# Transposed rows kept in memory between two stages, a merged last gate/up block, and one more step of lag in a projection pipeline

**Profile.** The page is one execution under the profiler, slowest core; times in us unless marked ns, Lnnn a source line. Parts: engine busy times, 40 slices in busy tenths (PEclk is TensorE's granted clock), DMA queues, the critical chain, the costliest instruction groups (busy, mean ns, idle before and its releaser), DMA issues. The chain is left out here.

```text
span 2158.6 us, 31747 instructions
## 1 busy us (share of the span) xinstructions
PE 1987.6 (92%) x10127; PEld 845.3 (39%) x10127; DVE 934.0 (43%) x2376; ACT 1399.8 (65%) x1944; POOL 284.9 (13%) x321
## 2 busy tenths in 40 slices
PE   6879999999999976777699999999999999999998
PEld 3545655655655643444122222222222222222237
DVE  7857878878878845776113331240000000000003
ACT  2433333333333313667699999999999999999962
POOL 1002303303303312444100000001000000000000
PEclk9989999999999989999799999999999999999999
DMA  9000000000000000233311011011011011001005
GB/s 271 1 0 1 1 0 0 0 0 0 0 0 0 0 8 20 91 115 101 96 31 31 16 31 30 16 31 49 17 30 30 15 30 30 18 26 30 15 1 166
DMA packets 59482, 72.56 MB, mean 34 GB/s; under 512 B 12830, under 2 KB 50888, under 8 KB 59400
## 3 DMA queue, kind: packets, MB, share of 16 engines
q1 hardware_dynamic: 54728, 69.91, 10.6%
q0 software_dynamic: 576, 1.57, 0.2%
q10 hardware_dynamic: 4096, 0.02, 0.1%
HBM read 45.38 MB, written 26.08 MB: 33 GB/s over the span
## 5 line engine op out<-in xcount | busy, mean ns | idle before, releaser
L1467 ACT ACTIVATE s_e<-s_sc 128x1024 f32<-128x1024 f32 (+1 forms) x1056 | 979.7, 1003 | 51.9 <-PE s_sc L1498 44.5
L1498 PE MATMUL s_sc<-s_q,s_k 99*128 99x512 bf16 x2048 | 535.8, 383 | 20.2 <-DMA s_q<-softmax_shift 18.4
L1510 PE MATMUL s_ob<-s_e,s_v 128*32 128x512 f32 x4096 | 545.6, 605 | 0.1
L1498 PEld LDWEIGHTS s_sc<-s_q,s_k 99*128 99x128 bf16 x2048 | 158.3, 98 | 527.0 <-ACT s_e L1467 390.2
L1622 DVE COPY s_o<-s_ob 128x512 f32<-128x512 f32 x32 | 22.1, 692 | 672.1 <-PE s_ob L1510 672.1
L1510 PEld LDWEIGHTS s_ob<-s_e,s_v 128*32 128x32 f32 x4096 | 80.8, 108 | 217.7 <-ACT s_e L1467 130.4
L653 ACT ACTIVATE m_th<-m_mm,t_bg 128x512 f32<-128x512 f32 (+1 forms) x48 | 33.0, 687 | 144.0 <-PE m_mm L577 144.0
L643 ACT ACTIVATE m_tf<-m_mm 128x352 f32<-128x352 f32 x64 | 29.6, 463 | 128.0 <-PE m_mm L544 127.9
L568 PE MATMUL m_out<-t_wdq,m_hqT 128*128 128x256 f32 (+1 forms) x384 | 94.4, 388 | 1.1 <-ACT m_hqT L600 1.1
L583 PE MATMUL m_out<-t_wd,m_hT 128*128 128x256 f32 (+1 forms) x384 | 94.5, 389 | 0.0
L544 PE MATMUL m_mm<-t_wgq,m_xqT 128*128 128x352 f32 x256 | 90.3, 476 | 3.9 <-DVEq L769 3.9
(11 more groups left out here) (298 smaller groups left out, 2492.2 us busy)
## 6 DMA issues: line engine op xcount, KB each, us to landing
qk_parts<-p_partsT SPq DMA_DIRECT2D x48, 256.0 KB, 3.0
s_q<-qk_parts SPq DMA_DIRECT2D x192, 64.0 KB
s_k<-qk_parts SPq DMA_DIRECT2D x192, 64.0 KB
t_x<-in_L_attn_x SPq DMA_DIRECT2D x8, 512.0 KB, 9.9
xn_rows<-p_xn SPq DMA_DIRECT2D x8, 512.0 KB, 2.9
x_rows<-t_x SPq DMA_DIRECT2D x8, 512.0 KB, 2.9
t_v<-x_rows SPq DMA_DIRECT2D x8, 512.0 KB, 7.5
out<-t_v SPq DMA_DIRECT2D x16, 256.0 KB, 2.3
```

The source lines that it names most:

```text
L1467: act.activation(ex_of(s)[:, 0:n], sc[s % BANKS_][:, 0:n], ACT.Exp, scale=D ** -0.5).then_inc(S["exp_done"].sem, 1)
L1498: last = pe.matmul(sc[s % BANKS_][:, j * 512:(j + 1) * 512], ks[h][:, kt * P:(kt + 1) * P], qs[h][:, qc * 512:(qc + 1) * 512], start=True, ...
L1510: last = pe.matmul(ob[h][32 * qc:32 * qc + 32, :], vh[h][:, kt, :], ex_of(s)[:, j * 512:(j + 1) * 512], start=kt == 0, stop=kt == KT - 1)
```

**Timings so far.**

- median of 3 runs: 2160.57 us
- the profiled execution, its span: 2160.37 us, 2158.6 us
- PE busy, share of the span: 1987.6 us, 92%
- ACT busy: 1399.8 us, 65%
- DVE busy: 934.0 us, 43%
- PE busy from 300 to 400 us (mixing): 96.13 of 100 us
- PE busy from 860 to 920 us (projecting): 46.18 of 60 us
- PE busy from 0 to 54 us (key-value, loading): 36.77 of 54 us

**Computes.**

```python
# layer 0 (x is normalised before it: xn)
q, k, v = split(xn @ Wqkv + bqkv)
qp, kp = elu(q) + 1, elu(k) + 1
attn = (qp @ (kp.T @ v)) / (qp @ kp.sum(rows) + 1e-6)
x1  = layer_norm(xn + attn, g1, b1)
ffn = (silu(x1 @ Wg + bg) * (x1 @ Wu + bu)) @ Wd + bd      # hidden width 682
a   = layer_norm(x1 + ffn, g2, b2)
f   = fp4(silu(fp4(xn) @ Wgq) * (fp4(xn) @ Wuq)) @ Wdq     # blockwise rounded, width 704
x   = x + a + f
# layer 1: projection to q, k, v and a light feed-forward of normalised rows,
# softmax attention over 16 heads, and a heavy feed-forward of 256 selected rows per batch
```

**Patch.**

- `phase_kv` keeps its transposed rows in two buffers of four tiles, and SyncE stores each to memory (512 KB) when its four tiles are copied. These stores stand in SyncE's order behind all loads. The copy of a group's first tile waits until the store of the group two before has landed.
- `phase_mix` has no "TX" steps; SyncE loads the transposed rows of group i after the last query projection of group i - 1. The order of the steps at the end of a turn changes.
- Gate and up of the rest of 42 are one matmul of 106 columns of weights (42 of gate, then up ending at row 106, from row 64); the up bias moves from ScalarE into VectorE's multiplication.
- In `phase_project` every function from the transpose on has one more step of lag.

```diff
@@ phase_kv
-xT = sb("xT", [P, G, CC, P])
+xT = sb("xT", [P, 2, CC, N4])
 def load_x(g):
+    after(sp, x_loaded[g % 4], g // 4 * 16)
...
-by_rows(T["wg"], w["Wg"], C, loaded)
+by_rows(T["wg"], w["Wg"][:, 0:WHOLE], C, loaded)
-by_rows(T["wu"], w["Wu"], C, loaded)
+by_rows(T["wu"], w["Wu"][:, 0:WHOLE], C, loaded)
+by_rows(T["wgu"][:, :, 0:LAST], w["Wg"][:, WHOLE:WHOLE + LAST], C, loaded)
+by_rows(T["wgu"][:, :, LAST:UP_AT + LAST], w["Wu"][:, WHOLE + LAST - UP_AT:WHOLE + LAST], C, loaded)
...
 by_rows(T["wproj"], w["W_proj"], C, loaded)
+for g in range(NG):
+    sp.wait_ge(xT_copied, G * (g + 1))
+    sp.dma_start(T["xT_rows"][g, :, :], xT[:, g % 2, :, :].rearrange("p c n -> p (c n)")).then_inc(xT_out[g % 2], 16)
...
 def copy_turn(t):
     act.wait_ge(turned, t + 1)
-    after(act, kv_ready, t - G + 1)
-    act.copy(xT[:, t % G, :, :], tp[t % 2][:, :, :]).then_inc(xT_copied, 1)
+    g = t // G
+    after(act, kv_ready, t - 2 * G + 1)
+    if g >= 2 and t % G == 0:
+        act.wait_ge(xT_out[g % 2], g // 2 * 16)
+    act.copy(xT[:, g % 2, :, t % G * P:(t % G + 1) * P], tp[t % 2][:, :, :]).then_inc(xT_copied, 1)
@@ phase_mix
+WHOLE, LAST, UP_AT = 640, 42, 64
-MIX_HEAD = [("TX", 0), ("TX", 1), ("XQ", 0), ("Q", 0), ("Q", 1), ...
+MIX_HEAD = [("XQ", 0), ("Q", 0), ("Q", 1), ...
-    ("TX", 0, 1), ("TX", 1, 1), ("FD", 3, 0), ("XQ", 0, 1), ("Q", 0, 1), ("Q", 1, 1), ("D", 0, 0), ...
+    ("Q", 0, 1), ("FD", 3, 0), ("XQ", 0, 1), ("Q", 1, 1), ("D", 0, 0), ...
+@blk.sync
+def _(sp):
+    for i in range(NG):
+        if i:
+            sp.wait_ge(S["pair_ready"].sem, S["pair_ready"].now(i - 1, PAIR_USE["Q", 1] + 1))
+            sp.wait_ge(xT_loaded, i * 16)
+        sp.dma_start(xT[:, :, :].rearrange("p c n -> p (c n)"), T["xT_rows"][i, :, :]).then_inc(xT_loaded, 16)
...
 # TensorE, step "G"
+if r0 == WHOLE:
+    for ch in range(CC):
+        last = pe.matmul(b[0][0:UP_AT + LAST, :], T["wgu"][:, ch, :], x1T[:, ch, :], start=ch == 0, stop=ch == CC - 1)
+else:
     for j, wt in enumerate((T["wg"], T["wu"])):
         for ch in range(CC):
             last = pe.matmul(b[j][0:rows, :], wt[:, ch, r0:r0 + rows], x1T[:, ch, :], start=ch == 0, stop=ch == CC - 1)
...
 # ScalarE, then VectorE
+if rows == LAST:
+    act.copy(tu[0:rows, n % 2, :], pair[pk][0][UP_AT:UP_AT + rows, :]).then_inc(S[f"pair_free{pk}"].sem, 1)
...
+if rows == LAST:
+    dve.scalar_tensor_tensor(hT[0:rows, n, :], tu[0:rows, n % 2, :], T["bu"][0:rows, n:n + 1], th[0:rows, n % 2, :], ALU.add, ALU.mult).then_inc(S["hT_ready"].sem, 1)
@@ phase_project
-LAST_LAG = 17
+LAST_LAG = 18
-for f, lag in ((turn_parts, 15), (light, 14), (turn_hidden, 12), (turn, 4), (project, 6)):        # TensorE
+for f, lag in ((turn_parts, 16), (light, 15), (turn_hidden, 13), (turn, 5), (project, 7)):
-if step % G == 0 and 0 <= (step - 12) // G < NG:                                                  # ScalarE
+if step % G == 1 and 0 <= (step - 13) // G < NG:
-for f, lag in ((copy_turn, 5), (square, 8), (copy_parts, 16), (copy_hidden, 13), (keep_v, 7), (high, 13)):
+for f, lag in ((copy_turn, 6), (square, 9), (copy_parts, 17), (copy_hidden, 14), (keep_v, 8), (high, 14)):
-for f, lag in ((weigh, 13), (bias, 10), (lowest, 14)):                                            # GpSimd
+for f, lag in ((weigh, 14), (bias, 11), (lowest, 15)):
-for f, lag in ((bias, 7), (hidden, 7), (rest, 14), (mean_square, 8), (stats, 0)):                 # VectorE
+for f, lag in ((bias, 8), (hidden, 8), (rest, 15), (mean_square, 9), (stats, 0)):
-for f, lag in ((normalise, 4), (score, 5), (add_light, 14)):
+for f, lag in ((normalise, 4), (score, 5), (add_light, 15)):
...
```

More of the change, by code:

```diff
@@ L129, in phase_kv @@
         qy, qm = sb("qy", [P, WIDE]), sb("qm", [P, WIDE])
-        xn, xT = sb("xn", [P, 2 * G, C]), sb("xT", [P, G, CC, P])
+        xn, xT = sb("xn", [P, 2 * G, C]), sb("xT", [P, 2, CC, N4])
         kb, ek, rk, kp = (sb(n, [P, G, C]) for n in ("kb", "ek", "rk", "kp"))
@@ L139, in phase_kv @@
             "var_ready", "pow_ready", "xn_ready", "turned", "xT_copied", "kv_ready", "k_biased", "v_kept", "k_exp", "kp_ready", "kv_summed", "sums_kept"))
-        x_loaded = [sem(f"x_loaded{g}") for g in range(NG)]
+        x_loaded = [sem(f"x_loaded{g}") for g in range(4)]
         wkv_loaded, gate_loaded, up_loaded, down_loaded, bias_loaded, turn_loaded, col_loaded, loaded = (sem(n) for n in (
             "wkv_loaded", "gate_loaded", "up_loaded", "down_loaded", "bias_loaded", "turn_loaded", "col_loaded", "loaded"))
+        xT_out = [sem(f"xT_out{k}") for k in range(2)]
         rounded, weight_turned, weight_copied, dve_order, const_set, ident_zero, ident_set = (sem(n) for n in (
@@ L205, in load_x @@
             def load_x(g):
-                sp.dma_start(T["x"][:, g * G:(g + 1) * G, :], x_in[g * G:(g + 1) * G, :, :].rearrange("n p c -> p n c")).then_inc(x_loaded[g], 16)
+                after(sp, x_loaded[g % 4], g // 4 * 16)
+                sp.dma_start(T["x"][:, g * G:(g + 1) * G, :], x_in[g * G:(g + 1) * G, :, :].rearrange("n p c -> p n c")).then_inc(x_loaded[g % 4], 16)
             def load_row(dst, src, lo, hi, event):
@@ L235, in _ @@
             by_rows(T["wproj"], w["W_proj"], C, loaded)
-            sp.wait_ge(loaded, 16 * (7 + len(T["rows"]) - 1))
+            for g in range(NG):
+                sp.wait_ge(xT_copied, G * (g + 1))
+                sp.dma_start(T["xT_rows"][g, :, :], xT[:, g % 2, :, :].rearrange("p c n -> p (c n)")).then_inc(xT_out[g % 2], 16)
+            sp.wait_ge(loaded, 16 * (9 + len(T["rows"]) - 1))
+            for k in range(2):
+                sp.wait_ge(xT_out[k], NG // 2 * 16)
         @blk.tensor
@@ L250, in project @@
                 for ch in range(CC):
-                    last = pe.matmul(mm[t % 2][:, :], xT[:, t % G, ch, :], T["wqkv"][:, ch, C:3 * C], start=ch == 0, stop=ch == CC - 1)
+                    last = pe.matmul(mm[t % 2][:, :], xT[:, t // G % 2, ch, t % G * P:(t % G + 1) * P], T["wqkv"][:, ch, C:3 * C], start=ch == 0, stop=ch == CC - 1)
                 last.then_inc(kv_ready, 1)
@@ L357, in stats @@
                 if t % G == 0:
-                    dve.wait_ge(x_loaded[t // G], 16)
+                    dve.wait_ge(x_loaded[t // G % 4], t // G // 4 * 16 + 16)
                     dve.wait_ge(o.sem, o.n)
@@ L422, in _ @@
             keep_sums(1)
-MIX_HEAD = [("TX", 0), ("TX", 1), ("XQ", 0), ("Q", 0), ("Q", 1), ("F", 0), ("F", 1), ("XQ", 1), ("N", 0), ("N", 1), ("HT", 0)]
+WHOLE, LAST, UP_AT = 640, 42, 64
+MIX_HEAD = [("XQ", 0), ("Q", 0), ("Q", 1), ("F", 0), ("F", 1), ("XQ", 1), ("N", 0), ("N", 1), ("HT", 0)]
 MIX_BODY = [("F", 2), ("FD", 0), ("F", 3), ("TY", 0), ("XQ", 2), ("TY", 1), ("F", 4), ("G", 0), ("G", 1), ("HT", 1), ("F", 5), ("FD", 1), ("XQ", 3),
@@ L431 @@
 MIX_TURN = [(k, n, 0) for k, n in MIX_BODY] + [
-    ("TX", 0, 1), ("TX", 1, 1), ("FD", 3, 0), ("XQ", 0, 1), ("Q", 0, 1), ("Q", 1, 1), ("D", 0, 0), ("F", 0, 1), ("D", 1, 0), ("F", 1, 1), ("XQ", 1, 1),
+    ("Q", 0, 1), ("FD", 3, 0), ("XQ", 0, 1), ("Q", 1, 1), ("D", 0, 0), ("F", 0, 1), ("D", 1, 0), ("F", 1, 1), ("XQ", 1, 1),
     ("D", 2, 0), ("N", 0, 1), ("D", 3, 0), ("N", 1, 1), ("HT", 0, 1)]
@@ L442 @@
         OUT_USE[_kind, _n] = len(OUT_USE)
-    if _kind in ("TX", "TY", "XQ"):
+    if _kind in ("TY", "XQ"):
         TURN_USE[_kind, _n] = len(TURN_USE)
@@ L455, in phase_mix @@
     HALF = HF // 2
+    assert HG == WHOLE + LAST
     GB, FB = blocks_of(HG), blocks_of(HF)
@@ L480, in phase_mix @@
         S = {n: Uses(sem("m_" + n), k) for n, k in names.items()}
-        dve_order, pool_order = sem("m_dve_order"), sem("m_pool_order")
+        dve_order, pool_order, xT_loaded = sem("m_dve_order"), sem("m_pool_order"), sem("m_xT_loaded")
         blk = c.enter_context(nc.Block())
+        @blk.sync
[5 more added lines that the diff above has]
+                sp.dma_start(xT[:, :, :].rearrange("p c n -> p (c n)"), T["xT_rows"][i, :, :]).then_inc(xT_loaded, 16)
         def pair_of(*use):
@@ L511, in step @@
             def step(kind, n, i):
[L512 to L519, removed]
+                if kind == "TY":
                     b = turn_for(i, kind, n)
@@ L527, in step @@
                     b = pair_for(i, kind, n)
+                    pe.wait_ge(xT_loaded, (i + 1) * 16)
                     for ch in range(CC):
-                        copied(i, "TX", ch)
                         last = pe.matmul(b[0][:, :], T["wqkv"][:, ch, n * P:(n + 1) * P], xT[:, ch, :], start=ch == 0, stop=ch == CC - 1)
@@ L574, in step @@
                     _, r0, rows = GB[n]
-                    for j, wt in enumerate((T["wg"], T["wu"])):
+                    if r0 == WHOLE:
                         for ch in range(CC):
-                            last = pe.matmul(b[j][0:rows, :], wt[:, ch, r0:r0 + rows], x1T[:, ch, :], start=ch == 0, stop=ch == CC - 1)
+                            last = pe.matmul(b[0][0:UP_AT + LAST, :], T["wgu"][:, ch, :], x1T[:, ch, :], start=ch == 0, stop=ch == CC - 1)
+                    else:
```

(33 more changed lines are left out.)

**Outcome.** Run time went down by 1.5%.

The changed kernel takes 2128.09 us (median of 4 runs, 2126.0 to 2130.45) against 2160.38 us (the kernel before, now 4 runs): a ratio of 0.985, 95% interval 0.9833 to 0.9867, so 32.3 us less. The forecast was 2130 us.

The account below looks back on a forecast made before the run. TensorE was taken to bound the mixing stage and to alternate with VectorE in the projection stage. The terms gave 2160.6 - 25 (mixing) - 24 (projection) + 18 (key-value) = 2130 us, between 2110 and 2150 eight times in ten.

Parts of the forecast that it names:

- Projecting: Projection stage: one more step of lag removes TensorE's 50.2 us of waits for normalised rows, group edges take part back; 24 us gained.
- Mixing: Mixing stage: merged last block and dropped transposes save up to 36 us of TensorE time, of which 25 us stay.
- 25 of 36 us: Mixing stage: 25 us kept of up to 36, as TensorE would reach the last tile's rounded hidden rows before VectorE finishes.
- The saved matmuls: Mixing stage: the merged last block replaces 64 matmul records by 32, so about 15 us of TensorE time go.
- the saved transposes: Mixing stage: transposes of the normalised rows leave, with 9.5 us busy and 11.9 us of idle ahead of them.
- The 11 us taken off: Mixing stage: the part of up to 36 us not kept, because TensorE would arrive before VectorE's rounded hidden rows.
- Key-value: Key-value stage: the ninth tile's copy waits for the first store, landing at about 53 us; some 18 us lost.

**Why the prediction was right in its sum, and where its terms were off.**

**The main cause.** The 32.3 us are the gain of the projection stage and the merged block: with the old lags put back the changed kernel took 2153.84 us, 25.7 more, and with the last gate and up matmuls apart again 2135.25 us, 7.2 more. Keeping the transposed rows in memory gave nothing in all: a kernel with that part alone took 2160.98 us against 2160.78. In its trace the mixing stage is 15.2 us shorter, with the new order of steps that no run parts from it, and a stall makes the key-value stage 12.8 us longer (14.1 in the changed kernel).

**Projecting: the mechanism right, the exact size luck.** The forecast was that TensorE's 50.2 us of waiting for rows normalised in the same step would go, that table loads at the edges of groups would take part back, and that 24 us would be left; the trace has 23.9. How much the edges would take was not worked out, so that the two numbers meet within 0.1 us is luck. The waits fell to 6.7 us, and 22.0 us of waits for ScalarE's copies appeared where 2.5 had been. Within a group, a step now takes 4.50 us (TensorE's projections start at 858.54, 863.04 and 867.53 us) where 5.76 was the rule once the pipeline was full (855.11 to 860.87). The step across the group's edge took 8.33 us, to 875.86. What lies in it is ScalarE's order at the edge of a group, in the changed kernel:

```profile
867.85 0.62 ACT L1072 CAST p_hi<-p_qk 128x512 bf16<-128x512 f32 x1
868.49 1.28 ACT L1060 ACT_TABLE_LOAD   x1
869.79 0.40 ACT L1060 ACTIVATE p_rms<-p_ms,p_eps 128x128 f32<-128x128 f32 x1
870.21 1.28 ACT L1066 ACT_TABLE_LOAD   x1
871.50 0.63 ACT L1066 ACTIVATE p_gl<-p_zb 128x512 f32<-128x512 f32 x1
872.04 0.35 ACT L1044 COPY p_xT<-p_tpx 128x256 f32<-128x256 f32 x1
872.29 0.63 ACT L1050 ACTIVATE p_sq<-p_qk 128x512 f32<-128x512 f32 x1
872.82 1.49 ACT L1080 COPY p_partsT<-p_tb 128x768 bf16<-128x768 bf16 x2
```

From 868.49 to 872.04 us ScalarE serves the square root and the GELU, 2.56 of 3.55 us of it table loads; the copies that free TensorE's banks come last, and TensorE, at the same time:

```profile
869.25 1.45 PE L1005 MATMUL p_vz<-t_wqkv,p_xT 128*128 128x384 f32 x4
873.75 0.27 PE L1025 MATMUL p_tb<-p_identb,p_hi 128*128 128x128 bf16 x2 [3.05 <-ACT p_partsT L1080]
```

stands 3.05 us. That this wait was uncovered by the new lag is shown: with the old lags it is 4.6 us in all, not 22.0. That the table loads are its cause is read from this order; a run without them was not made. The Trainium skill, "ScalarE: Activation LUTs", section "What ACT_TABLE_LOAD costs", gives about 1283 ns for a load and about 1380 ns for a drain beside it. The load agrees with 1.28 us; no drain is to be seen here, since in these rows each load begins 0.02 us after the instruction ahead of it ends and the next begins 0.01 to 0.02 us after the load. The measurement decides: a switch cost 1.3 us in this place.

**Mixing: the place right, but most of the loss lay elsewhere.** The forecast kept 25 of 36 us, because with a shorter last block TensorE would come to the rounded hidden rows of a group's last tile before VectorE had them ready; 22.0 stayed. That does happen: in the changed kernel the weight load (PEld) for their transposes waits 0.99 us for VectorE, and with gate and up apart again no such wait is there:

```profile
689.04 0.89 DVE L83 TENSOR_TENSOR m_hq<-m_qy,m_scale 128x704 f32<-128x704 f32 x1
689.98 0.61 PEld L577 LDWEIGHTS m_tp<-t_ident,m_hq 128*128 128x128 f32 x6 [0.99 <-DVE m_hq L83]
```

But it costs little: from the last gate/up matmuls to these transposes TensorE takes 2.03 us, and 1.81 with gate and up apart, which is 0.22 us in a turn and some 1.5 us in seven. The rows of before had room to say so. VectorE is done there at 693.20 us, 1.7 us ahead of the transposes, and the block became some 1.8 us shorter:

```profile
694.88 0.87 PE L562 MATMUL m_tp<-t_ident,m_hq 128*128 128x128 f32 x6
```

The larger wait stands three steps on, at the rounded rows of the next group, 5.6 us in seven pieces of up to 0.81:

```profile
695.42 0.69 DVE L83 TENSOR_TENSOR m_xq<-m_qy,m_xscale 128x512 f32<-128x512 f32 x1
696.17 0.44 PE L551 MATMUL m_tp<-t_ident,m_xq 128*128 128x128 f32 x2 [0.81 <-DVE m_xq L83]
```

With gate and up apart again, that wait is gone. The saved matmuls were worth 7.2 of 15.3 us, and the saved transposes 15.2 of 21.4, of which 5.3 had lain inside the first group's wait and never on the path: there TensorE waited 3.65 us, transposed for 1.64 and waited 4.47 for the rounded rows, and now it waits for these rows 9.77 us in one piece. That point was missed: the idle time ahead of an instruction was counted as gain, although in one group of eight another wait stood right behind it. The 11 us taken off were not worked out from the waits, and that they come near the 14 that were lost is partly luck.

**Key-value: the mechanism right, the price too high by 4 us.** The forecast was that the ninth tile's copy would wait for a store that is issued behind SyncE's last load, some 18 us, and that all of it would be lost. ScalarE waited 17.8 us. The length agrees partly by luck: the wait was put from the tile's transpose at 35.24 us to a landing at about 53, and ran from 37.45 to 55.21, some 2 us later at both ends. The store, issued at 46.13 us, took some 9 us to land. The step that failed takes ScalarE's wait for the stage's loss: TensorE still had work up to 41.7 us and lost 14.0, and the stage ends 14.1 us later. With the stores issued by ScalarE itself as soon as four tiles were copied, the wait is gone, the stage is 0.7 us longer than before the change, and the kernel takes 2113.09 us.

A loss put 4 us too high and a gain put 3 us too high work against each other in the sum. So 2130 us lies nearer to 2128.09 than the terms are to theirs, and that is luck.

**What to carry to other kernels.**

A transfer that frees a buffer belongs on a queue whose order lets it start when its data are ready; behind a list of loads on one engine it waits for their issue, and here that cost about as much as the transfer saved in the mixing stage. When a pipeline's engine waits in every step for something made in the same step by another engine, one more step of lag pays, up to the next engine that is late; here that was ScalarE at the edges of groups, where it has extra work. Idle time ahead of an instruction is a gain only where no other wait would fill it: look at what stands next.

**What was not expected of the hardware.**

After the 14 us in which TensorE stood still, its first projection of a tile ran four matmul records in 3.23 us instead of 1.88, and over the window from 36 to 60 us the granted clock was 0.72 of full speed, where it was 1.00 in the same window before the change and with the stores on ScalarE's queue. These are the two levels, 1.2 and 2.4 GHz, mixed in one window. The four records are 1.35 us longer (3.23 - 1.88), which is small beside the 14.1 us; whether it lay on the path is not shown.
